# First cross-attention read of a two-layer gated decoder: mask added in PSUM, softmax divided by rows before the turn, and the first six weight transfers sent as two each

## The chip, the cores and the metric

The kernel runs on the 8 cores of one Trainium2 chip. Each core does one of the 8 batch elements (128 tokens of width 256) through both layers; all cores read the same expert weights from memory, and each its own tokens and context. The time is the device time in microseconds of the slowest core. The kernel before takes 150.26 us (median of 3 runs, 150.24 to 150.29).

## The reference, cut to what matters

Everything is float32. Masks, gains and biases arrive as inputs.

```python
x = x + tanh(g_xattn[0]) * xattn0(layernorm(x), ctx, mask)    # this read is what the change touches
x = x + tanh(g_ffn[0])   * moe0(layernorm(x))                 # 8 experts, width 1024, top 2, gelu
x = x + tanh(g_xattn[1]) * xattn1(layernorm(x), ctx, ctx)     # sigmoid scores
x = x + tanh(g_ffn[1])   * moe1(layernorm(x))                 # 64 experts, width 176, top 6, and a shared one, silu

def xattn0(h, ctx, mask):            # h, ctx: 128 x 256 a core; mask: 128 columns, true = kept
    s = h @ ctx.T / sqrt(256)
    s = where(mask, s, -1e30)
    p = softmax(s, axis=-1)
    return p @ ctx if any(mask) else 0
```

## The kernel before, in words

The 8 x 1024 hidden columns of layer 0 are cut into 16 units of 512 (`UNIT`), those of layer 1 into 22 more; a shared expert stands between. For a unit v TensorE does `up(v)` (16 matmul passes per unit in the trace: 4 chunks x 2 halves of the width x 2 passes that a float32 matmul takes), ScalarE the gelu, VectorE and ScalarE split the hidden values and the down weights into a high and a low float32r part, and TensorE does `down0(v)` with 12 matmuls. In layer 0 the order on TensorE is up(v), down0(v-2), written out by hand. VectorE adds an expert's output to x after both its units (`add_expert`, L659, recorded at L661), and the first matmul of expert e >= 2 waits for the add of expert e-2.

**Weights.** SyncE issues all weight transfers in one queue: the tokens (128 KB), `w_first` (up weights of unit 0, 512 KB), and then one transfer a pair (`load_pair`, L213, recorded at L220): pair v holds the up weights of unit v+1 and the down weights of unit v, 8 KB for each of 128 partitions, 1 MB. There are 12 slots (`PAIR_SLOTS`). After 16 pairs come the router weights of layer 1 and the shared expert's up and down weights, then the pairs of layer 1. A pair has one semaphore a slot; `up(v)` waits for pair v-1 whole, and ScalarE's split of the down weights of unit v (`upper_weights`, L474) for pair v whole. VectorE's part of the split is L600.

**The first read.** Its work is a chain over the engines:

- TensorE warms up (`keep_warm`, 8 matmuls of zeros), multiplies the tokens by 1/256 to get the mean (L372), turns the tokens to rows with a matmul by the identity (L376). VectorE subtracts the mean (L688, `xc_t`), and takes the variance of the rows (L594, L595); GpSimd raises it to -1/2 (L241, `rstd`).
- TensorE multiplies the centred tokens with the context: scores (L382). Then it makes the mean of the context (L385), turns the context to rows in bank `ps_a` (L388), and puts the residual into the banks that the read will be added to (L393, L397), and one more matmul of zeros.
- VectorE copies the kept scores over a tile of -1e30 (L694, `masked`), takes the row maximum (L695), makes the bias of the exponential (L697) and a gate for rows with nothing kept (L701). ScalarE first centres the context rows (L520, `ctx_c`), then takes the exponential (L523).
- TensorE turns the probabilities (L400), ScalarE copies them out (L526). Meanwhile VectorE sums the rows (L705), inverts (L706), multiplies by the gate (L707), TensorE spreads that number along rows by turning its broadcast (L403), and VectorE multiplies both (L713, `probs_g`).
- TensorE multiplies by the context (L407, L410), ScalarE copies the result out (L529), and `up(0)` starts. The second norm's statistics are taken beside it, and `up(1)` begins the units proper. From there TensorE has work without a gap until the end of layer 0.

At layer 0's end stand, in this order on VectorE: the split of unit 15's down weights, the add of expert 5, the hidden split of unit 15, the add of expert 6, the split of the shared down weights (L605, which waits for ScalarE's L479 and so for `sh_down_in`), the add of expert 7, the third norm. ScalarE splits unit 16's down weights (L474) ahead of its part of the third norm (L544).

## Time and profile before

| | |
|---|---|
| median of 3 runs | 150.26 us |
| the profiled execution's own time | 150.06 us |
| its span on the slowest core (core 5), and on all cores | 148.3 us; 147.6 to 148.3 us |
| TensorE matmul busy / weight load | 142.9 us (96%) / 136.1 us (92%) |
| VectorE, ScalarE, GpSimd busy | 110.6, 92.1, 5.1 us |
| TensorE's share of the chain that ended last | 95% |
| moved by DMA | 41.74 MB, mean 281 GB/s |

The profile is one execution, recorded on the core that took longest. PE is TensorE's matmul, PEld its weight load, DVE is VectorE, ACT is ScalarE, POOL is GpSimd, SPq the queue of SyncE. Times of rows are from the start of the span. A float32 matmul stands as two passes, and so as x2 in a row. The 1.76 us between the span and the execution's own time lie outside the recorded instructions.

### The profile page before, as it was taken

Reading aid. Unit: us, or ns where it says so; the run is one execution under the profiler, and the core shown is the slowest. Engines: PE = TensorE matmul, PEld = TensorE weight load, DVE = VectorE, ACT = ScalarE, POOL = GpSimd, SP = SyncE. Lnnn points to the kernel's source line nnn. Section 1 sums busy time; section 2 is a strip of 40 time slices with the busy share of each in tenths; the row PEclk is TensorE's granted clock in tenths of the full one; section 3 lists DMA queues with packets and bytes.
Section 4 is the critical chain, followed back from the end, with each engine's and each line's share of the span. In section 5 each row is a group of like instructions: output and inputs, shape, how many; then the busy total and the mean of one; then the engine's idle time right before and its main releaser. Section 6 shows DMA issues by size and latency. Waiting matters only on the chain.

```text
span 148.3 us, 2918 instructions; the slowest of 8 cores (147.6 to 148.3 us)
## 1 busy us (share of the span) xinstructions
PE 142.9 (96%) x1102; PEld 136.1 (92%) x1102; DVE 110.6 (75%) x197; ACT 92.1 (62%) x171; POOL 5.1 (3%) x15
## 2 busy tenths in 40 slices
PE   7979999999999999989999999999999999999992
PEld 8968999989999999977999999999999999999992
DVE  0356999778987777886689987766777776777762
ACT  3037966765856666657669976566666556666330
POOL 2011400000000000000100000000000000000000
PEclk9999999999999999999999999999999999999999
DMA  5999999999999999999999999999999999200001
GB/s 136 257 287 332 296 365 349 327 327 371 320 347 349 336 343 307 338 338 349 345 332 336 356 312 325 298 345 347 345 336 351 349 316 360 93 0 0 0 4 35
DMA packets 6509, 41.74 MB, mean 281 GB/s; under 512 B 728, under 2 KB 1248, under 8 KB 1760
## 3 DMA queue, kind: packets, MB, share of 16 engines
q1 hardware_dynamic: 6336, 41.36, 83.9%
q10 hardware_dynamic: 160, 0.20, 0.4%
q8 instruction: 9, 0.15, 0.4%
q14 instruction: 4, 0.03, 0.1%
HBM read 41.42 MB, written 0.13 MB: 280 GB/s over the span
## 4 chain that ended last, share of the span: by engine, by line
PE 95%; DVE 2%; ACT 1%; issue 1%; DVEq 0%; ACTq 0%
PE ps_up L296 46%; PE ps_o L335 14%; PE ps_o L337 7%; PE ps_o L324 6%; PE ps_o L326 6%; PE ps_o L325 5%; PE ps_up L264 3%; PE ps_up L310 2%; PE ps_m L358 1%; PE ps_up L443 1%; PE ps_o L376 1%; PE ps_a L372 1%; PE ps_o L382 1%; PE ps_up L433 0%; PE ps_up L407 0%
## 5 line engine op out<-in xcount | busy, mean ns | idle before, releaser
L296 PE MATMUL ps_up<-xt,weights_sb 128*128 128x128 f32 x592 | 71.9, 275 | 0.0
L296 PEld LDWEIGHTS ps_up<-xt,weights_sb 128*128 128x128 f32 x592 | 69.1, 192 | 0.9
L600 DVE TENSOR_TENSOR split<-weights_sb,split 128x1024 fp32r<-128x1024 f32 x38 | 46.3, 1219 | 0.0
L474 ACT ACTIVATE split<-weights_sb 128x1024 fp32r<-128x1024 f32 x38 | 40.2, 1062 | 0.9 <-DMA weights_sb<-in_w_pairs 0.9
L335 PE MATMUL ps_o<-split,hid_hi 128*128 128x512 f32 x84 | 32.0, 415 | 0.0
L610 DVE TENSOR_TENSOR hid_lo<-hid,hid_hi 128x512 fp32r<-128x512 f32 (+1 forms) x38 | 26.1, 686 | 1.0 <-ACT hid_hi L484 0.5
L496 ACT ACTIVATE hid<-ps_up,packed 128x128 f32<-128x128 f32 x60 | 17.2, 371 | 14.5 <-PE ps_up L296 14.5
L507 ACT ACTIVATE act_sb<-ps_up 128x512 f32<-128x512 f32 x21 | 12.6, 598 | 18.9 <-PE ps_up L296 18.9
L671 DVE TENSOR_TENSOR hid<-act_sb,comb_t 128x512 f32<-128x512 f32 x21 | 14.5, 692 | 12.6 <-ACT act_sb L507 12.6
L337 PE MATMUL ps_o<-split,hid_lo 128*128 128x256 f32 x84 | 23.5, 280 | 0.0
L324 PE MATMUL ps_o<-split,hid_hi 128*128 128x256 f32 x68 | 20.4, 300 | 0.0
L325 PE MATMUL ps_o<-split,hid_hi 128*128 128x256 f32 x68 | 19.2, 283 | 0.0
L326 PE MATMUL ps_o<-split,hid_lo 128*128 128x256 f32 x68 | 19.2, 283 | 0.0
L335 PEld LDWEIGHTS ps_o<-split,hid_hi 128*128 128x128 f32 x84 | 15.8, 189 | 2.9
L337 PEld LDWEIGHTS ps_o<-split,hid_lo 128*128 128x128 f32 x84 | 15.9, 190 | 0.0
L484 ACT ACTIVATE hid_hi<-hid 128x512 fp32r<-128x512 f32 (+1 forms) x22 | 13.6, 619 | 2.8 <-DVE hid L778 1.3
L324 PEld LDWEIGHTS ps_o<-split,hid_hi 128*128 128x128 f32 x68 | 13.0, 191 | 0.5 <-issue 0.3
L325 PEld LDWEIGHTS ps_o<-split,hid_hi 128*128 128x128 f32 x68 | 13.0, 191 | 0.0
L326 PEld LDWEIGHTS ps_o<-split,hid_lo 128*128 128x128 f32 x68 | 13.0, 191 | 0.0
L618 DVE CAST hid_hi<-hid 128x512 fp32r<-128x512 f32 x16 | 6.8, 425 | 7.1 <-ACT hid L496 3.8
L264 PE MATMUL ps_up<-const-float32-0.0 128*128 128x128 f32 x20 | 4.5, 398 | 0.8 <-PEq L864 0.8
L264 PEld LDWEIGHTS ps_up<-const-float32-0.0 128*128 128x128 f32 x20 | 4.2, 302 | 0.8 <-issue 0.7
(149 smaller groups left out, 85.2 us busy)
## 6 DMA issues: line engine op xcount, KB each, us to landing
weights_sb<-in_w_pairs SPq DMA_DIRECT2D x37, 1024.0 KB, 27.4
sh_up_sb<-in_w_sh_up SPq DMA_DIRECT2D x1, 768.0 KB, 28.9
weights_sb<-in_w_first SPq DMA_DIRECT2D x1, 512.0 KB, 5.9
weights_sb<-in_w_last SPq DMA_DIRECT2D x1, 512.0 KB, 22.2
sh_down_sb<-in_w_sh_down SPq DMA_DIRECT2D x1, 384.0 KB, 27.6
packed<-in_pack ACTq DMA_DIRECT2D x1, 190.0 KB, 3.1
packed<-in_pack SPq DMA_DIRECT2D x1, 128.0 KB, 2.9
out_x<-x_rows SPq DMA_DIRECT2D x1, 128.0 KB, 1.7
```

The source lines that it names most:

```text
L296: m = nc.tensor.matmul(dst[:, c * S:(c + 1) * S], up_of(v)[:, k, c * P:(c + 1) * P], (xr_t if v == 0 else xt)[:, k, :], start=k == 0, stop ...
L324: nc.tensor.matmul(dst, hi, weights[:, 0, cols], start=start and c == 0, stop=False)
L325: nc.tensor.matmul(dst, hi, weights[:, 1, cols], start=False, stop=False)
L326: m = nc.tensor.matmul(dst, lo, weights[:, 0, cols], start=False, stop=stop and c == CHUNKS - 1)
L335: nc.tensor.matmul(dst[:].rearrange("p (h d) -> p h d", h=2), hi, weights[:, :, cols], start=start and c == 0, stop=False)
L337: m = nc.tensor.matmul(dst[:, D:2 * D], lo, weights[:, 0, cols], start=False, stop=stop and c == chunks - 1)
L474: nc.scalar.activation(split[:, v % SPLIT_SLOTS, 0, :], down_of(v), ACT.Copy).then_inc(w_hi, 1)
L484: nc.scalar.activation(hid_hi[:, at % HID_SLOTS, 0:chunks, :], hid[:, at % 2, 0:chunks, :], ACT.Copy).then_inc(hid_hi_done, 1)
L496: m = nc.scalar.activation(hid[:, v % 2, c, :], src, ACT.Gelu_apprx_tanh, bias=packed[:, col:col + 1])
L600: nc.vector.tensor_tensor(split[:, slot, 1, :], down_of(v), split[:, slot, 0, :].bitcast(F32), ALU.subtract).then_inc(w_lo, 1)
L610: nc.vector.tensor_tensor(hid_lo[:, slot, 0:chunks, :], hid[:, at % 2, 0:chunks, :], hid_hi[:, slot, 0:chunks, :].bitcast(F32), ALU.subtra ...
L671: nc.vector.tensor_tensor(hid[:, at % 2], act_sb[:, at % 2], comb1_t[:].unsqueeze(1).broadcast_to([P, CHUNKS, S]), ALU.mult).then_inc(scal ...
```

## The change

**In the first read.** The mask is made a summand, (mask - any kept) x 1e30, on VectorE (L681, L682 of the changed kernel), and TensorE puts it into the scores' bank with a matmul by the identity (L382) ahead of the scores (L386), which are accumulated onto it. ScalarE scales the context by 1/16 for that (`ctx_s`, L514). VectorE takes the maximum from the bank itself (L693). ScalarE's exponential reads the bank, with `rstd` as its scale, and gives the row sums too (L517, `accum_out`). VectorE inverts the sum and multiplies the rows by it (L699, L700, `probs_n`), TensorE turns the result (L403), and VectorE multiplies by the gain while it copies it out (L702). The gain's gate is now made once from the mask (L685). The turned tokens (L379) and context (L389) use the transpose instead of a matmul by the identity; the context rows go to bank `ps_b`, VectorE copies them (L697) before ScalarE centres them (L523), and ScalarE does that after the exponential. GpSimd's multiplication is gone.

**In the transfers.** Pairs 0 to 5 are issued as two transfers each (`APART` = 6), 4 KB a partition: first the up weights of unit v+1 with a semaphore of their own, then the down weights of unit v. `up(1)` to `up(6)` wait for the first half alone. The bytes and their order by pairs stay.

```diff
@@ sync: load_pair
...
                     sp.wait_ge(w_lo, v - PAIR_SLOTS + 1)
-                if v < UNITS - 1:
+                if v < APART:
+                    sp.dma_start(up_of(v + 1).rearrange("p k f -> p (k f)"), w_pairs[v, :, 0:UP]
+                                 ).then_inc(early_up_in[v + 1], 16)
+                    sp.dma_start(down_of(v), w_pairs[v, :, UP:UP + DOWN]).then_inc(pair_in[v], 16)
+                elif v < UNITS - 1:
                     sp.dma_start(weights_sb[:, v % PAIR_SLOTS], w_pairs[v]).then_inc(pair_in[v % PAIR_SLOTS], 16)
                 else:
@@ gpsimd
             root(0)
-            pool.wait_ge(rstd_ready, 1)
-            pool.tensor_scalar(score_scale[:], rstd[:], float(D) ** -0.5, None, ALU.mult).then_inc(scale_ready, 1)
             root(1)
@@ tensor: up(v)
-                if v == 0:
-                    pe.wait_ge(first_up_in, 16)
+                if v <= APART:
+                    pe.wait_ge(early_up_in[v], 16)
                 else:
                     pe.wait_ge(pair_in[(v - 1) % PAIR_SLOTS], 16 * ((v - 1) // PAIR_SLOTS + 1))
                 for c in range(CHUNKS):
@@ tensor: first read
             m.then_inc(mean_done, 1)
             for k in range(KD):
-                m = nc.tensor.matmul(ps_o[1][:, k * P:(k + 1) * P], x_in_t[:, k, :], ident[:], start=k == 0,
-                                     stop=k == KD - 1)
+                m = nc.tensor.transpose(ps_o[1][:, k * P:(k + 1) * P], x_in_t[:, k, :], ident[:])
             m.then_inc(rows_turned, 1)
-            pe.wait_ge(second_in, 16)
+            pe.wait_ge(mask_ready, 1)
+            nc.tensor.matmul(ps_o[0][:, 0:S], ident[:], mask_add[:], start=True, stop=False)
+            pe.wait_ge(ctx_s_ready, 1)
             pe.wait_ge(xc_ready, 1)
             for k in range(KD):
-                m = nc.tensor.matmul(ps_o[0][:, 0:S], xc_t[:, k, :], ctx_t[:, k, :], start=k == 0, stop=k == KD - 1)
+                m = nc.tensor.matmul(ps_o[0][:, 0:S], xc_t[:, k, :], ctx_s[:, k, :], start=False, stop=k == KD - 1)
             m.then_inc(score0_done, 1)
+            for k in range(KD):
+                m = nc.tensor.transpose(ps_b[:, k * P:(k + 1) * P], ctx_t[:, k, :], ident[:])
+            m.then_inc(ctx_turned, 1)
             for k in range(KD):
                 m = nc.tensor.matmul(ps_m[:, 0:1], ctx_t[:, k, :], mean_of[:, 0:1], start=k == 0, stop=k == KD - 1)
             m.then_inc(ctx_mean_done, 1)
-            for k in range(KD):
-                m = nc.tensor.matmul(ps_a[:, k * P:(k + 1) * P], ctx_t[:, k, :], ident[:], start=k == 0,
-                                     stop=k == KD - 1)
-            m.then_inc(ctx_turned, 1)
             for k in range(KD):
                 nc.tensor.matmul(ps_up[k][:, 0:S], ident[:], xc_t[:, k, :], start=True, stop=False)
...
             keep_warm(WARM_SOFTMAX0)
-            pe.wait_ge(probs_ready, 1)
-            nc.tensor.transpose(ps_b[:, 0:S], probs[:, 0:S], ident[:]).then_inc(probs_turned, 1)
-            pe.wait_ge(gain_ready, 1)
-            pe.wait_ge(ctx_low_ready, 1)
-            nc.tensor.transpose(ps_m[:, 0:S], row_gain[:].broadcast_to([P, P]), ident[:]).then_inc(gain_spread, 1)
+            pe.wait_ge(probs_n_ready, 1)
+            nc.tensor.transpose(ps_a[:, 0:S], probs_n[:], ident[:]).then_inc(probs_turned, 1)
             pe.wait_ge(probs_g_ready, 1)
             pe.wait_ge(ctx_c_ready, 1)
             for k in range(KD):
@@ scalar
             act.wait_ge(second_in, 16)
+            nc.scalar.activation(ctx_s[:], ctx_t, ACT.Copy, scale=float(D) ** -0.5).then_inc(ctx_s_ready, 1)
             nc.scalar.activation(tanh_g[:], gains, ACT.Tanh).then_inc(gains_ready, 1)
+            act.wait_ge(max_ready, 1)
+            nc.scalar.activation(probs[:], ps_o[0][:, 0:S], ACT.Exp, bias=neg_max[:], scale=rstd[:],
+                                 accum_out=row_sum[:]).then_inc(probs_ready, 1)
             act.wait_ge(ctx_mean_done, 1)
             nc.scalar.activation(ctx_low[:], ps_m[:, 0:1], ACT.Copy, scale=-1.0).then_inc(ctx_low_ready, 1)
             act.wait_ge(ctx_low_ready, 1)
-            act.wait_ge(ctx_turned, 1)
-            nc.scalar.activation(ctx_c[:], ps_a[:, 0:D], ACT.Identity, bias=ctx_low[:]).then_inc(ctx_c_ready, 1)
-            act.wait_ge(max_ready, 1)
-            act.wait_ge(scale_ready, 1)
-            nc.scalar.activation(probs[:, 0:S], masked[:, 0:S], ACT.Exp, bias=neg_max[:], scale=score_scale[:]
-                                 ).then_inc(probs_ready, 1)
-            act.wait_ge(probs_turned, 1)
-            nc.scalar.activation(probs_t[:], ps_b[:, 0:S], ACT.Copy).then_inc(probs_t_ready, 1)
+            act.wait_ge(ctx_rows_ready, 1)
+            nc.scalar.activation(ctx_c[:], ps_b[:, 0:D], ACT.Identity, bias=ctx_low[:]).then_inc(ctx_c_ready, 1)
             for k in range(KD):
                 act.wait_ge(x_turned, k + 1)
                 nc.scalar.activation(xr_t[:, k, :], ps_up[k][:, 0:S], ACT.Copy).then_inc(x_kept, 1)
@@ vector
-            nc.vector.memset(masked[:, 0:S], NEG)
-            nc.vector.memset(masked[:, S:S + 1], LEAST_MAX)
-            nc.vector.memset(probs[:, S:S + 1], LEAST_SUM)
             nc.vector.memset(pext[0][:], -1.0)
             nc.vector.memset(stats[:, 6:8], 0.0)
             nc.vector.memset(stats[:, 8:9], D * EPS)
             link(nc.vector.memset(pext[1][:], -1.0))
+            dve.wait_ge(second_in, 16)
+            link(nc.vector.tensor_reduce(any_kept[:], mask_sb, AX_X, ALU.max))
+            nc.vector.tensor_scalar(mask_add[:], mask_sb, any_kept[:], FAR, ALU.subtract, ALU.mult
+                                    ).then_inc(mask_ready, 1)
+            dve.wait_ge(gains_ready, 1)
+            link(nc.vector.tensor_tensor(read_gain[:], any_kept[:], tanh_g[:, 0:1], ALU.mult))
             dve.wait_ge(first_in, 16)
             dve.wait_ge(mean_done, 1)
             nc.vector.tensor_tensor(xc_t[:], x_in_t, ps_a[:, 0:S].unsqueeze(1).broadcast_to([P, KD, S]), ALU.subtract
                                     ).then_inc(xc_ready, 1)
             dve.wait_ge(rows_turned, 1)
             statistics(ps_o[1][:, 0:D])
-            dve.wait_ge(second_in, 16)
             dve.wait_ge(score0_done, 1)
-            link(nc.vector.copy_predicated(masked[:, 0:S], mask_sb, ps_o[0][:, 0:S]))
-            link(nc.vector.tensor_reduce(row_max[:], masked[:], AX_X, ALU.max))
+            link(nc.vector.tensor_reduce(row_max[:], ps_o[0][:, 0:S], AX_X, ALU.max))
             dve.wait_ge(rstd_ready, 1)
-            nc.vector.scalar_tensor_tensor(neg_max[:], row_max[:], -float(D) ** -0.5, rstd[:], ALU.mult, ALU.mult
-                                           ).then_inc(max_ready, 1)
-            dve.wait_ge(gains_ready, 1)
-            count_in(nc.vector.tensor_scalar(row_gate[:], row_max[:], LEAST_MAX, tanh_g[:, 0:1], ALU.is_gt, ALU.mult))
-            dve.wait_ge(ctx_c_ready, 1)
-            nc.vector.tensor_copy(ctx_rows[:], ps_a[:, 0:D]).then_inc(ctx_rows_ready, 1)
+            nc.vector.tensor_scalar(neg_max[:], row_max[:], -1.0, rstd[:], ALU.mult, ALU.mult).then_inc(max_ready, 1)
+            dve.wait_ge(ctx_turned, 1)
+            nc.vector.tensor_copy(ctx_rows[:], ps_b[:, 0:D]).then_inc(ctx_rows_ready, 1)
             dve.wait_ge(probs_ready, 1)
-            link(nc.vector.tensor_reduce(row_sum[:], probs[:], AX_X, ALU.add))
             link(nc.vector.reciprocal(row_inv[:], row_sum[:]))
-            nc.vector.tensor_tensor(row_gain[:], row_inv[:], row_gate[:], ALU.mult).then_inc(gain_ready, 1)
-            dve.wait_ge(probs_t_ready, 1)
-            dve.wait_ge(gain_spread, 1)
-            nc.vector.tensor_tensor(probs_g[:], probs_t[:], ps_m[:, 0:S], ALU.mult).then_inc(probs_g_ready, 1)
+            nc.vector.tensor_scalar(probs_n[:], probs[:], row_inv[:], None, ALU.mult).then_inc(probs_n_ready, 1)
+            dve.wait_ge(probs_turned, 1)
+            nc.vector.tensor_scalar(probs_g[:], ps_a[:, 0:S], read_gain[:], None, ALU.mult
+                                    ).then_inc(probs_g_ready, 1)
             dve.wait_ge(read0_done, 1)
             statistics(ps_o[1][:, 0:D])
             count_in(nc.vector.tensor_copy(xs, ps_o[1][:, 0:D]))
```

TensorE's queue from the turned tokens to the read, before:

```order
L376 MATMUL ps_o<-ident,packed 128x128 x2
L382 MATMUL ps_o<-packed,xc_t 128x128 x2
L385 MATMUL ps_m<-mean_of,packed 128x1 x2
L388 MATMUL ps_a<-ident,packed 128x128 x2
L393 MATMUL ps_up<-xc_t,ident 128x128 x2
L397 MATMUL ps_o<-ident,packed 128x128 x2
L264 MATMUL ps_up<-const-float32-0.0 128x128
L400 MATMUL ps_b<-ident,probs 128x128
L403 MATMUL ps_m<-ident,row_gain 128x128
L407 MATMUL ps_up<-probs_g,ctx_c 128x128 x2
```

and in the changed kernel (here a row's count is of instructions as written, not of passes):

```order
L379 MATMUL ps_o<-ident,packed 128x128 x2
L382 MATMUL ps_o<-mask_add,ident 128x128
L386 MATMUL ps_o<-ctx_s,xc_t 128x128 x2
L389 MATMUL ps_b<-ident,packed 128x128 x2
L392 MATMUL ps_m<-mean_of,packed 128x1 x2
L396 MATMUL ps_up<-xc_t,ident 128x128 x2
L400 MATMUL ps_o<-ident,packed 128x128 x2
L267 MATMUL ps_up<-const-float32-0.0 128x128
L403 MATMUL ps_a<-ident,probs_n 128x128
L407 MATMUL ps_up<-probs_g,ctx_c 128x128 x2
```

The mask's matmul stands new between the turned tokens and the scores, the turned context has moved ahead of the context's mean, and one turn is left where two stood before L407.

VectorE's queue over the same stretch, before:

```order
L688 TENSOR_TENSOR xc_t<-packed,ps_a 128x256
L594 BN_STATS stats<-ps_o 128x6
L595 BN_AGGR mean_var<-stats 128x2
L694 COPY_PREDICATED masked<-packed,ps_o 128x128
L695 TENSOR_REDUCE row_max<-masked 128x1
L697 SCALAR_TENSOR_TENSOR neg_max<-row_max,rstd 128x1
L701 TENSOR_SCALAR row_gate<-row_max,tanh_g 128x1
L703 COPY ctx_rows<-ps_a 128x256
L705 TENSOR_REDUCE row_sum<-probs 128x1
L706 RECIPROCAL row_inv<-row_sum 128x1
L707 TENSOR_TENSOR row_gain<-row_inv,row_gate 128x1
L713 TENSOR_TENSOR probs_g<-probs_t,ps_m 128x128
```

and in the changed kernel:

```order
L681 TENSOR_REDUCE any_kept<-packed 128x1
L682 TENSOR_SCALAR mask_add<-packed,any_kept 128x128
L685 TENSOR_TENSOR read_gain<-any_kept,tanh_g 128x1
L688 TENSOR_TENSOR xc_t<-packed,ps_a 128x256
L591 BN_STATS stats<-ps_o 128x6
L592 BN_AGGR mean_var<-stats 128x2
L693 TENSOR_REDUCE row_max<-ps_o 128x1
L695 TENSOR_SCALAR neg_max<-row_max,rstd 128x1
L697 COPY ctx_rows<-ps_b 128x256
L699 RECIPROCAL row_inv<-row_sum 128x1
L700 TENSOR_SCALAR probs_n<-probs,row_inv 128x128
L702 TENSOR_SCALAR probs_g<-ps_a,read_gain 128x128
```

Three instructions on the mask and the gain now stand ahead of `xc_t`; between the scores and the read VectorE has six where it had nine.

## Rows read from the trace of the kernel before

**Rows 1.** The page: busy time by engine; GB/s in 40 slices of the span.
```profile
PE 142.9 (96%) x1102; PEld 136.1 (92%) x1102; DVE 110.6 (75%) x197; ACT 92.1 (62%) x171; POOL 5.1 (3%) x15
...
GB/s 136 257 287 332 296 365 349 327 327 371 320 347 349 336 343 307 338 338 349 345 332 336 356 312 325 298 345 347 345 336 351 349 316 360 93 0 0 0 4 35
```

**Rows 2.** Chain that ended last, core 5, first read: start us, us, what.
```profile
5.37 0.85 PE ps_o L376 x4
6.22 0.83 PE ps_o L382 x4
...
9.27 0.17 DVE row_inv L706
...
9.46 0.17 DVE row_gain L707
...
9.68 0.34 PE ps_m L403
...
10.11 0.30 DVE probs_g L713
...
10.45 0.71 PE ps_up L407 x4
```

**Rows 3.** Timeline, core 5: start us, us, engine, line, op [idle before <-releaser].
```profile
7.08 0.55 POOL L241 TENSOR_TENSOR rstd<-mean_var,minus_half 128x1 f32<-128x1 f32 x1 [5.39 <-DVE mean_var L595]
7.17 0.30 DVE L694 COPY_PREDICATED masked<-packed,ps_o 128x128 f32<-128x128 uint8 x1 [0.24 <-PE ps_o L382]
...
8.43 0.48 ACT L523 ACTIVATE probs<-masked,neg_max,score_scale 128x128 f32<-128x128 f32 x1
```

**Rows 4.** Groups by form, core 5: busy us, mean ns | idle before.
```profile
L631 DVE TENSOR_REDUCE row_max<-ps_o 128x1 f32<-128x64 f32 x1 | 0.2, 226 | 1.1 <-PE ps_o L363 1.1
...
L633 DVE TENSOR_SCALAR neg_max<-row_max,rstd 128x1 f32<-128x1 f32 x1 | 0.2, 214 | 0.0
```

**Rows 5.** Timeline, core 5, second read: a ScalarE operation that gives row sums.
```profile
68.20 0.39 ACT L547 ACTIVATE score<-ps_a 128x256 f32<-128x256 f32 x1 [0.69 <-PE ps_a L436]
68.48 0.20 ACT L547 ACTIVATION_READ_ACCUMULATOR score<-ps_a 128x1 f32 x1
```

**Rows 6.** Chain, core 5: one turn and four passes of up(0) behind it.
```profile
13.01 0.32 PE ps_b L269
13.33 0.45 PE ps_up L296 x4
```

**Rows 7.** All cores: span and granted TensorE clock.
```profile
core 0: 147.6 us, clock 1.000
...
core 2: 147.7 us, clock 0.998
...
core 5: 148.3 us, clock 1.000
```

**Rows 8.** Matmuls on `xt`, cores 0, 2, 5: ns min/median/max; first (up(1)) and last start.
```profile
L296 PE MATMUL ps_up<-xt,weights_sb x592: 270/275/377, 13.3 to 140.3; 128*128 128x128 f32 x198
...
L296 PE MATMUL ps_up<-xt,weights_sb x592: 270/275/377, 12.9 to 140.5; 128*128 128x128 f32 x198
...
L296 PE MATMUL ps_up<-xt,weights_sb x592: 270/275/377, 14.0 to 141.0; 128*128 128x128 f32 x198
```

**Rows 9.** Timeline, core 2, end of layer 0.
```profile
58.75 1.06 ACT L474 ACTIVATE split<-weights_sb 128x1024 fp32r<-128x1024 f32 x1 [0.99 <-DMA weights_sb<-in_w_pairs]
...
60.98 0.48 DVE L661 SCALAR_TENSOR_TENSOR x_rows<-ps_o,comb,x_rows 128x256 f32<-128x256 f32 x1
```

**Rows 10.** Waits on core 2 between 59 and 64 us: total, times, longest.
```profile
PEld ps_o L324 <- DVE x_rows L661: 0.5, 1, 0.5
```

**Rows 11.** Timeline of ScalarE, core 5, end of layer 0 and third norm.
```profile
58.69 1.08 ACT L474 ACTIVATE split<-weights_sb 128x1024 fp32r<-128x1024 f32 x1
...
64.96 1.06 ACT L474 ACTIVATE split<-weights_sb 128x1024 fp32r<-128x1024 f32 x1 [0.88 <-DMA weights_sb<-in_w_pairs]
...
67.11 0.40 ACT L544 ACTIVATE xn<-x_low,rstd 128x128 f32<-128x128 f32 x1 [1.09 <-POOL rstd L241]
```

28 lines of the change are left out of this document (14 added, 14 removed).

## The prediction

> **What bounds the kernel now.** I read the page first. TensorE is busy 96% of the span [rows 1], so what counts is how early its stream of expert work begins, and whether anything it waits for comes late after that. In the page's slices the DMA engines move 300 to 370 GB/s from the sixth slice on, up to about 125 us [rows 1]: the transfers too run without a pause, as a second stream beside TensorE's.
>
> Then the chain of waits. It passes through the first read, and there it hops from engine to engine: the turned tokens and the scores at half pace (0.85 and 0.83 us for four passes each, where four passes later take 0.45 us [rows 2, 6]), then VectorE and ScalarE, a turn of the gain (0.34 us), the product (0.30 us), and the read at 10.45 us [rows 2]. Behind it the order is fixed and TensorE full, so a read that starts earlier moves up(0) and all that follows by as much.
>
> Last the cores against each other, for they hold an experiment already made. On core 0 up(1) starts at 13.3 us, on core 5 at 14.0 us, and core 0's span is 0.7 us shorter: the whole lead arrives [rows 7, 8]. Core 2 starts up(1) at 12.9 us, 1.1 us ahead of core 5, but ends only 0.6 us ahead [rows 7, 8]. Its loss is seen at the end of layer 0: ScalarE waits 0.99 us for pair 15, its split begins at 58.75 us, the add of expert 5 ends at 60.98 + 0.48 = 61.46 us, and TensorE's first down matmul of expert 7 stands 0.5 us for that add [rows 9, 10]. So a lead over core 5 is given in full up to about 0.7 us, and beyond that the weight transfers decide. This is what the forecast turns on, since the result is the slowest core's time.
>
> **The change part by part: the read.** I walk core 5's chain.
>
> - Turned tokens: four passes, 0.85 us [rows 2], become two turns. A turn took 0.32 us, most of it its way through the array, where four passes took 0.45 us [rows 6]; two turns in a row share that way, so I take 0.32 us for both, 0.7 of the four passes, and at the early pace 0.7 x 0.85 = 0.60 us. Bounds 0.32 us (not slowed) and 0.85 us (no gain).
> - Mask's matmul: two passes at that pace, 0.42 us, half of the 0.83 us of four [rows 2]. Together 0.60 + 0.42 - 0.85 = +0.17 us ahead of the scores. A part is covered, as the scores' later passes then fall into the faster pace; I take +0.1 us, bounds -0.2 (all of it under the wait for the centred tokens) and +0.42. Scores end at 7.05 + 0.1 = 7.15 us.
> - Maximum: VectorE's copy started 0.12 us after the scores, at 7.17 [rows 2, 3], so the maximum starts at 7.27. The copy of 0.30 us is gone. A maximum over 64 columns of a bank takes 0.23 us [rows 4]; for 128 I take 0.30 (bounds 0.23 and 0.42, which is an operation over twice the columns at its slowest): 7.57.
> - Bias: 0.03 us hand-over and 0.21 us [rows 4]: 7.81. It needs `rstd`, which ended at 7.63 [rows 3] and now comes earlier by the shorter turn of the tokens; it is not last.
> - Exponential: starts 0.04 us later, 7.85, against 8.43 [rows 3], since the centring of the context no longer stands ahead of it. It takes 0.48 us [rows 3]. The row sums end 0.09 us behind such an operation (68.68 against 68.59 [rows 5]): 8.42. Bounds for that addition 0 and 0.20, the whole row. VectorE's row sum goes.
> - Inverse and rows divided: start 0.03 later, 8.45; 0.19 us from an inverse to the next operation (9.27 to 9.46 [rows 2]); 0.29 for 128 columns, as the 0.30 of the product [rows 2]: 8.93.
> - Turn, gain, read: 0.05 us to TensorE, as before L403; 0.43 us from a turn's start to the product's (9.68 to 10.11); 0.34 us from there to the read (10.11 to 10.45 [rows 2]): 8.98 + 0.43 + 0.34 = 9.75 us.
>
> So the read starts 10.45 - 9.75 = 0.70 us earlier. With the bounds of all these terms: 0.3 to 1.0 us.
>
> Beside that chain: VectorE's three operations on mask and gain, ScalarE's scaled context and tanh come when the second transfer has landed, before the mean is done on core 5; on a core where that transfer lands late they hold up the centring by some 0.2 us, and such cores are not the slowest. The copy of the context rows (0.42 us by its like before) fits between the bias and the inverse only just: 7.81 to 8.25, the inverse starts at 8.45. ScalarE's centring follows the exponential, 8.4 to 9.1 with the small negation, and the read needs it at 9.75. GpSimd's multiplication was on no path. TensorE's fillers between scores and turn lose two passes' worth and gain nothing.
>
> **The change part by part: the transfers.** Six more issues on SyncE, which has nothing else to do, and more issues than the queue takes at once; later ones then stand behind earlier ones, as now. Order and bytes stay. What it gives: up weights come half a transfer earlier. TensorE does not wait for any of them on core 5 now; its shorter read brings that need 0.7 us forward and the split brings the landing about 1.5 us forward, so no new wait. By itself: 0 us. What it costs: rows of 4 KB instead of 8. In the slices with the small first transfers the rate is 257 and 287 GB/s, against some 340 later [rows 1]. If all 6.3 MB of the split pairs went at 287 instead of 340 that would be 22.0 - 18.5 = 3.4 us of later landing for every pair after; if 4 KB rows cost nothing, 0. The low slices are also the start of the stream, so I take 0.2 us, near the low end.
>
> The Trainium skill, DMA: Bandwidth & Descriptors, under Rules for kernel authors, asks for at least 1 MiB in each DMA; the six split pairs go below that, the third rival says what it would do here. Its table concerns a transfer that stands alone, and in these slices many stand queued behind each other.
>
> **Sum.** Core 5: 148.3 - 0.70 = 147.6 us. Its ScalarE split of unit 15 began at 58.69 without a wait [rows 11] and would now begin at 57.99; the split of unit 16 already waits for its pair and ends at 64.96 + 1.06 = 66.02 us, and the next work of ScalarE was at 67.11 [rows 11], now 66.41: still clear by 0.4 us. Core 2 was already held by pair 15, so its read's gain is worth nothing: 147.7 + 0.2 = 147.9 us, and it or a core like it becomes the slowest. Landings differ between executions, so I take the middle of 147.6 and 147.9, 147.75. That is 148.3 - 147.75 = 0.55 us less than the profiled execution's span; its own time of 150.06 us becomes 149.5, and the median, which was 0.2 us above the profiled execution, 150.26 - 0.55 = 149.7 us.
>
> **The rivals.**
>
> 1. The lead arrives whole: the late pair on core 2 was that execution's chance. For: core 0 kept all of its 0.7 us. Against: core 2, and on core 5 the reserve of 0.4 us. 150.26 - 0.75 = 149.5 us, to 149.3 at the read's upper bound.
> 2. The transfers take nearly all of it: whichever core has the latest pair 15 ends where it ends now or some tenths later, about 148.1 us instead of 147.9. For: rows 9 and 10. Against: 0.4 us of delay is needed. 150.26 - 0.2 = 150.1 us: no difference that can be told.
> 3. The split transfers go at the rate of the early slices, for all six pairs: everything lands up to 3.4 us later. Core 2 is held in full: 147.7 + 3.4 = 151.1 us of span, 3.5 over the forecast of 147.6 for core 5. It turns into a loss as soon as landings are later by 148.3 - 147.7 = 0.6 us. For: the low slices. Against: they are the start of all queues on all cores. At half that rate's penalty: 149.4 us of span, 151.4 us of time.
> 4. TensorE stays at its early pace for longer. Its granted clock reads 1.000 on core 5 [rows 7], yet four passes took 0.85 us at 5.4 us and 0.45 us at 13.3 us [rows 2, 6], which is the ratio of its two levels, 1.2 and 2.4 GHz; ahead of the rise the engine had run matmuls without a pause from its start. Two turns now stand in that run. If the rise comes only after up(0), the passes of the turns, the read and up(0)'s 16 cost about 0.1 us each more: 4 + 2 + 16 + the turn, some 2.3 us, less the 0.7: 150.26 + 1.6 = 151.9 us. For: the early part is the only place where cores differ in pace. Against: the turns are 0.6 us among 5 us of ordinary matmuls. The Trainium skill, TensorE: Matmul & The Clock Gate, Part 4 (PE-mode transpose), says that turns do not count as activity the way matmuls do; by that rule this rival is the one that would come true, and the rows show turns only where ordinary matmuls surround them.
>
> **How the numbers follow.** Forecast (0.4 to 0.7 us faster) 0.47; rival 1 0.22; rival 2 0.17; rival 3 0.07; rival 4 0.05; 0.02 for that the kernel turns out otherwise. A measurement of this kernel tells 0.2%, 0.3 us, from no change, so below 149.96 is faster. Forecast and rival 1 lie there, and a part of rival 2: 0.72. Between 149.96 and 150.56: the rest of rival 2 and the weak ends of 3 and 4: 0.17. Slower: 0.11. The range reaches from rival 1's 149.3 to rival 2's 150.1 and a little over: 149.3 to 150.2.
>
> **What would show each step.** In the changed profile on the slowest core: the read's first matmul 0.6 to 0.8 us earlier; the exponential starting within 0.1 us of 7.85 and its sum at 8.4; one turn; no wait of the read for the centred context; scores at most 0.2 us later. Cores 0 and 2 no longer ahead of core 5 by as much; ScalarE's waits for pairs present on more cores, and at the end of layer 0 a wait of TensorE for the add of expert 5 on the core that ends last. The forecast is wrong if up(1) starts less than 0.5 us earlier, if any up(v) waits for its half, or if pair 15 lands over 0.6 us later than now.

## The result: slower by 2.6%, and the profile after

The changed kernel takes 154.36 us (median of 6 runs, 153.26 to 169.84), the kernel before, run beside it, 150.19 us (150.08 to 150.29). The ratio is 1.0256, with a 95% interval of 1.023 to 1.0282. The prediction was 149.7 us, 149.3 to 150.2: wrong in size and in sign. (The 169.84 us is one execution in which two cores were granted 0.857 of TensorE's clock; it isn't in the ratio.)

The profiled execution took 154.77 us. Spans and granted clocks of the cores of the changed kernel, to be held against [rows 7]:

```profile
core 0: 148.8 us, clock 1.000
core 1: 149.0 us, clock 1.000
core 2: 152.1 us, clock 0.989
core 3: 152.9 us, clock 0.989
core 4: 149.8 us, clock 1.000
core 5: 150.2 us, clock 1.000
core 6: 150.4 us, clock 1.000
core 7: 151.4 us, clock 1.000
```

Before, all cores lay within 147.6 to 148.3 us. Now they are 4.1 us apart. Every core's instructions are the same, so what has come apart is something that the cores don't have alike: when data arrives and, on cores 2 and 3, the granted clock. The page of the changed kernel (core 3, the slowest):

```profile
PE 144.9 (95%) x1099; PEld 136.7 (89%) x1099; DVE 111.1 (73%) x194; ACT 92.7 (61%) x172; POOL 4.9 (3%) x14
...
PEclk9999999999999999997799999999999999999999
...
GB/s 119 156 304 341 292 203 327 344 317 352 341 326 354 349 330 324 344 348 334 367 332 356 330 339 347 343 334 339 341 304 319 332 349 305 42 0 0 0 4 34
DMA packets 7374, 41.75 MB, mean 273 GB/s; under 512 B 824, under 2 KB 1344, under 8 KB 3392
...
PE 67%; DMA 18%; SPq 7%; DVE 3%; ACT 1%; issue 1%; POOL 0%; DVEq 0%; POOLq 0%
PE ps_up L299 33%; DMA sh_down_sb<-in_w_sh_down 18%; PE ps_o L338 13%; PE ps_o L340 7%; SPq L234 6%; PE ps_up L267 2%; PE ps_up L313 2%; PE ps_o L327 1%; PE ps_o L329 1%; PE ps_o L328 1%; SPq L225 1%; PE ps_m L361 1%; PE ps_up L443 1%; PE ps_a L375 1%; PE ps_a L436 1%
```

Three things are to be seen. In the GB/s row the second slice has 156 where [rows 1] has 257, and the sixth 203 where [rows 1] has 365; from the seventh on the rows are alike. In the row of shares by line 18% of the chain that ended last is the arrival of `sh_down_sb`, the shared expert's down weights, the last transfer that layer 0 needs. And in the clock row two slices in the middle stand at 7.

The two dips are not an idle queue. Core 3 in stretches, first of the kernel before, then of the changed kernel (columns: stretch, its length, busy time and count of each engine, granted clock, busy share of the DMA engines, GB/s):

```profile
16.00:20.00 4.00, 4.00 (x35) 3.85 (x34) 3.83 (x11) 4.00 (x11) 1.75 (x1) 1.00 1.04 330
20.00:24.00 4.00, 4.00 (x37) 4.00 (x36) 3.81 (x13) 2.13 (x6) 0.00 (x0) 1.00 0.98 344
```

```profile
6.00:8.00 2.00, 2.00 (x17) 1.88 (x17) 1.44 (x6) 0.24 (x1) 0.55 (x1) 1.00 0.71 143
...
16.00:20.00 4.00, 4.00 (x35) 3.85 (x35) 3.78 (x14) 3.40 (x8) 1.59 (x1) 1.00 1.02 288
20.00:24.00 4.00, 4.00 (x37) 3.98 (x37) 3.79 (x7) 2.52 (x7) 0.00 (x0) 1.00 0.95 202
...
66.00:70.00 4.00, 2.20 (x17) 1.95 (x16) 1.98 (x4) 2.65 (x3) 0.00 (x0) 1.00 1.02 349
70.00:74.00 4.00, 3.82 (x14) 2.68 (x13) 2.48 (x5) 2.23 (x7) 0.55 (x1) 0.62 0.96 330
```

From 20 to 24 us the DMA engines are busy for 0.95 of the time and move 202 GB/s, where before, busy for 0.98 of it, they moved 344. The same bytes take the engines longer. (The share counts a packet whole in the stretch in which it starts, so the 0.71 at 6 to 8 us is too low: with each packet's time laid where it was spent, the mean over the cores is 0.91 there, and before 0.97.) The transfers run without a pause to the end, so what is lost stays lost: pair 5, the last that is split, lands at 29.5 us in the mean over the cores instead of 26.5, pair 15 at 60.9 instead of 58.0. Worked out from the landing records of all cores, `sh_down_sb` has landed whole at 65.4 us in the mean (64.1 to 67.0), before at 61.6 us (61.3 to 62.2), and its first and its last of 16 shares lie 4.5 us apart instead of 2.0.

How that reaches the end is told by the chain of waits on core 3 (start us, us, what):

```profile
27.30 1.64 SPq L225
...
29.77 9.01 SPq L234
38.83 28.15 DMA sh_down_sb<-in_w_sh_down
67.00 0.85 ACT sh_split L479
67.94 0.96 DVE sh_split L602
68.90 0.41 DVE x_rows L658
69.33 0.44 DVE stats L591
```

and TensorE's wait behind it (timeline, core 3):

```profile
69.35 0.70 PE L429 MATMUL ps_m<-x_rows,ident 128*128 128x256 f32 x2 [1.80 <-DVE x_rows L658]
```

`sh_down_sb` lands at 67.0 us, ScalarE and VectorE split it, and only then comes the add of the last expert (L658), for VectorE takes them in this order. TensorE, which needs the finished rows, stands for 1.8 us. The add of the last expert started at 65.22 us on core 5 before and starts at 68.82 us here: 3.6 us later. From there to the end of the span it was 148.3 - 65.2 = 83.1 us and is 152.9 - 68.8 = 84.1 us. This last 1.0 us goes with the clock: behind the stand, 70 to 74 us, the granted clock was 0.62. Core 2, where the clock fell too, has 84.1 us from its last add to its end; the six cores where it did not fall have 82.8 to 83.3 us. 3.6 + 1.0 = 4.6 us is the difference between the two spans.

The read, on the other hand, was the better for the change. Core 5 of the changed kernel (timeline: start us, us, engine, line, op [idle before <-releaser]), to be held against [rows 2, 3]:

```profile
5.44 0.30 PEld L382 LDWEIGHTS ps_o<-mask_add,ident 128*128 128x128 f32 x2 [0.39 <-DVE mask_add L682]
...
6.06 0.68 PE L386 MATMUL ps_o<-ctx_s,xc_t 128*128 128x128 f32 x4
6.64 0.55 POOL L246 TENSOR_TENSOR rstd<-mean_var,minus_half 128x1 f32<-128x1 f32 x1 [4.94 <-DVE mean_var L592]
6.78 0.29 DVE L693 TENSOR_REDUCE row_max<-ps_o 128x1 f32<-128x128 f32 x1 [0.29 <-PE ps_o L386]
7.30 0.21 DVE L695 TENSOR_SCALAR neg_max<-row_max,rstd 128x1 f32<-128x1 f32 x1 [0.23 <-POOL rstd L246]
7.55 0.46 ACT L517 ACTIVATE probs<-ps_o,neg_max,rstd 128x128 f32<-128x128 f32 x1 [2.33 <-DVE neg_max L695]
7.91 0.19 ACT L517 ACTIVATION_READ_ACCUMULATOR probs<-ps_o,neg_max,rstd 128x1 f32 x1
8.13 0.16 DVE L699 RECIPROCAL row_inv<-row_sum 128x1 f32<-128x1 f32 x1 [0.28 <-ACT probs L517]
...
8.33 0.29 DVE L700 TENSOR_SCALAR probs_n<-probs,row_inv 128x128 f32<-128x128 f32 x1
...
8.67 0.33 PE L403 MATMUL ps_a<-ident,probs_n 128*128 128x128 f32 x1
9.04 0.35 DVE L702 TENSOR_SCALAR probs_g<-ps_a,read_gain 128x128 f32<-128x128 f32 x1 [0.42 <-PE ps_a L403]
...
9.44 0.71 PE L407 MATMUL ps_up<-probs_g,ctx_c 128*128 128x128 f32 x4 [0.44 <-DVE probs_g L702]
```

The read's first matmul starts at 9.44 us instead of 10.45, and up(1) starts between 12.4 and 13.2 us on all cores instead of 12.9 to 14.0 [rows 8]. A part of core 5's 1.0 us is chance. Its TensorE came to the faster pace earlier in this execution than in the one before, as the four passes of the tokens' mean show, ahead of anything that the change touches on TensorE (timelines of core 5, before and changed):

```profile
4.31 1.06 PE L372 MATMUL ps_a<-packed,mean_of 128*128 128x128 f32 x4
4.39 0.68 PE L375 MATMUL ps_a<-packed,mean_of 128*128 128x128 f32 x4
```

In the mean over the cores the read starts at 9.35 us instead of 10.07, 0.72 us earlier. Cores at like pace say nearly the same: where those passes took 1.06 us (core 6 in both) 10.15 and 9.47 us, where they took 0.68 and 0.69 us (core 0 before, core 7 changed) 9.77 and 9.11 us.

### The profile page after: what moved, and what is told of

It is laid out like the page before. It is cut to its first block, busy times and chain, and to the rows that moved or that the text cites. A ratio compares the mean times of both kernels' runs of the same rounds, so it can differ in the third digit from the quotient of the medians.

```text
span 152.9 us, 2912 instructions; the slowest of 8 cores (148.8 to 152.9 us)
## 1 busy us (share of the span) xinstructions
PE 144.9 (95%) x1099; PEld 136.7 (89%) x1099; DVE 111.1 (73%) x194; ACT 92.7 (61%) x172; POOL 4.9 (3%) x14
## 4 chain that ended last, share of the span: by engine, by line
PE 67%; DMA 18%; SPq 7%; DVE 3%; ACT 1%; issue 1%; POOL 0%; DVEq 0%; POOLq 0%
PE ps_up L299 33%; DMA sh_down_sb<-in_w_sh_down 18%; PE ps_o L338 13%; PE ps_o L340 7%; SPq L234 6%; PE ps_up L267 2%; PE ps_up L313 2%; PE ps_o L327 1%; PE ps_o L329 1%; PE ps_o L328 1%; SPq L225 1%; PE ps_m L361 1%; PE ps_up L443 1%; PE ps_a L375 1%; PE ps_a L436 1%
## 5 line engine op out<-in xcount | busy, mean ns | idle before, releaser
L327 PEld LDWEIGHTS ps_o<-split,hid_hi 128*128 128x128 f32 x68 | 12.9, 190 | 1.9 <-DVE x_rows L658 1.3
L329 PEld LDWEIGHTS ps_o<-split,hid_lo 128*128 128x128 f32 x68 | 12.9, 190 | 0.0
```

The source lines that it names most:

```text
L327: nc.tensor.matmul(dst, hi, weights[:, 0, cols], start=start and c == 0, stop=False)
L329: m = nc.tensor.matmul(dst, lo, weights[:, 0, cols], start=False, stop=stop and c == CHUNKS - 1)
```

## The experiments

My theory after this: the split of the transfers is the whole loss, the read a gain. Rivals: the read's order costs too; and within the split, that it is (a) the greater number of transfers, (b) rows of 4 KB, (c) the holes between them, or (d) the way in which two transfers share one stretch.

The runs e1 to e16 were made on chips that granted TensorE's clock at only 0.91 to 0.97 on most cores, for the kernel before as well. There TensorE is later and late data costs it less, so these times are held only against the kernel before that ran beside them on the same chip, or core by core at equal granted clock, and what they tell best is when data lands. For the times of e1 to e9 and e14 there is no ratio with an interval, as their dies ran at unequal clocks in most executions, and nothing is concluded from them by themselves. Where an expectation names times near 150 us, that is for the full clock, which only e17 and e18 met on all cores. "Landing" is that of `sh_down_sb`, the mean over the cores. It is 61.6 us in the kernel before and 65.4 us in the changed kernel. Those two were not profiled beside the experiments, so the nearer measure is the kernel with the changed read and whole pairs that ran on the same chip (e1, e5, e9, e13, e17):

| whole pairs, changed read | how much later the others beside it landed (us) |
|---|---|
| e1: 61.5 us | e2 3.4; e3 1.0; e4 0.3 |
| e5: 61.8 us | e6 0.8; e7 1.6; e8 9.3 |
| e9: 61.8 us | e11 3.6; e12 0.1 |
| e13: 61.4 us | e14 3.0; e15 0.9; e16 4.4 |
| e17: 63.2 us | e18 3.7 |

Each landing is of one execution. The first four runs of that kernel, 61.4 to 61.8 us, show what a difference of 0.4 us is worth.

### The read alone, the split alone

e1, e5, e9 and e13 are one kernel, the changed one with whole pairs:

```
-APART = 6
+APART = 0
```

> The changed first read with every pair sent whole, as before. Theory A (the loss is made by the split transfers alone): pairs land as before, sh_down at 61.3 to 62.3 us, the read's first matmul at about 9.5 us, and the time is 149.4 to 149.8 us, ratio 0.995 to 0.998. Rival B (the earlier read itself makes the transfers late, since TensorE, ScalarE and VectorE then draw on memory earlier): landings 2 us or more later as in the changed kernel, 153 us or more.

> The same kernel as in the first experiment: the changed read, every pair whole. There the TensorE clock was granted at 0.93 to 0.96 for all kernels, before included, so that TensorE was slow enough to hide late transfers; this run is for the time at full clock. Landings as before (sh_down at about 61.5 us). Theory A: 149.3 to 149.8 us, ratio 0.994 to 0.998, the read 0.7 to 1.0 us earlier and a part of it lost to pair 15. Rival (the lead is eaten by the transfers whole): within 0.2% of before.

> The changed read with whole pairs once more, beside the two reordered kernels of this call, since both runs so far fell on chips that granted TensorE 0.91 to 0.96 of its clock. At full clock 149.3 to 149.8 us (ratio 0.994 to 0.998); where the clock is granted at 0.93 again, a ratio of 0.993 to 0.997, as in the first two.

> The changed read with whole pair transfers. My theory, that the split of the transfers is the cause of the whole loss and the read by itself a gain: sh_down lands at about 61.7 us as in the kernel before, and where TensorE is granted full clock the time is 149.1 to 149.6 us beside some 150.2 of the kernel before (at equal granted clock about 1 us shorter per core). The rival, that the changed read also costs time at full clock that slow TensorE hid: 150.2 us or more.

Measured: landing 61.5, 61.8, 61.8 and 61.4 us; times 157.86, 158.73, 156.64 and 155.99 us beside 158.39, 159.78, 156.97 and 156.65 us of the kernel before. e13, with 10 runs, has a ratio of 0.9963 (0.9943 to 0.9983). Cores at equal granted clock are about 0.9 us shorter than those of the kernel before: at 0.94 the medians are 153.3 and 154.1 us, at 0.96 151.2 and 152.1 us, at 0.98 149.2 and 150.1 us. So without the split the landing is what it was, and the read's lead arrives whole, while TensorE is slow.

e2 and e14 are the kernel before with the split only:

```
+                if v < APART:
+                    sp.dma_start(up_of(v + 1).rearrange("p k f -> p (k f)"), w_pairs[v, :, 0:UP]
+                                 ).then_inc(early_up_in[v + 1], 16)
+                    sp.dma_start(down_of(v), w_pairs[v, :, UP:UP + DOWN]).then_inc(pair_in[v], 16)
```

> The read of before with the first six pairs sent as two transfers each. Theory A: the loss is here whole, sh_down lands 3 to 5 us later than before (64 to 67 us), and as the read is not earlier either the time is 153.5 to 155 us, ratio 1.022 to 1.032. Rival B: within 0.3 us of before.

> The kernel before with the first six pair transfers as two each. My theory: sh_down lands some 3.3 us later than before, and at full clock, where TensorE reaches the end of layer 0 earliest, the time is 153.5 to 155.5 us, as late as the changed kernel or later, since it lacks the read's gain. The rival, that the loss needs the earlier read as well: under 152 us at full clock. Where the granted clock is 0.93 to 0.96 again: within 1 us of the kernel before.

Measured: landing 64.9 and 64.4 us, 3.4 and 3.0 us later than with whole pairs on the same chip; times 158.91 beside 158.39 us, and 156.5 beside 156.65 us. The lateness is the split's own: it needs nothing of the changed read. With a TensorE as slow as this it costs next to nothing, so on such a chip alone the split looks harmless. The GB/s row of e2, and under it that of e1:

```profile
GB/s 119 169 333 372 161 315 378 304 324 334 345 357 332 343 338 322 360 345 345 343 336 364 338 345 345 340 343 349 311 307 319 361 313 63 0 0 0 0 0 34
```

```profile
GB/s 121 221 321 315 300 355 357 321 347 353 328 340 364 334 325 339 347 355 345 343 326 345 330 315 315 336 347 326 340 362 338 328 289 3 4 0 0 0 0 34
```

Both dips of the changed kernel are in e2 (169 and 161), and neither is in e1 (221 and 300).

### What it is about the split

Every kernel of this group has the changed read and changes only where the first six pairs lie in memory and how they are fetched. Copies of them in another layout are given as a further input, so they also lie elsewhere in memory.

e3, e6 and e15: two transfers, but each half a region of 512 KB of its own, without holes.

```
-                    sp.dma_start(down_of(v), w_pairs[v, :, UP:UP + DOWN]).then_inc(pair_in[v], 16)
+                    sp.dma_start(down_of(v), w_half[v, 1]).then_inc(pair_in[v], 16)
```

> The changed kernel, with the halves of the first six pairs laid out in memory as 512 KB regions without gaps, so that a transfer reads every byte of its region; still twelve transfers with rows of 4 KB. Theory A1 (the gap of 4 KB between the rows that one transfer reads is what slows it): loss gone, 149.4 to 149.9 us. Rival A2 (rows of 4 KB are slow wherever they lie): as the changed kernel, 153.5 to 155 us. Rival A3 (the number of transfers in the queue): also 153.5 to 155 us.

> The changed kernel with halves in regions without gaps, for its time at full clock. In the first run of it sh_down landed at 62.5 us in the mean over the cores, 1.0 us after that of whole pairs and 2.9 before that of the changed kernel. Theory A1 (gaps are most of it, the number of transfers the rest): landing again 62.3 to 63 us, and a time between: 150.0 to 151.2 us, ratio 0.999 to 1.007. If gaps do not matter at full clock: 153.5 us and more.

> The changed kernel with each half in a contiguous region of its own. Landing of sh_down about 62.5 us, 0.9 after the kernel before. My theory (the loss follows the landing): at full clock 149.6 to 150.6 us, so that nearly all of the 4 us loss goes with the layout of the halves. The rival (two transfers a pair cost the time in whatever layout): 152 us or more.

Measured: landing 62.5, 62.6 and 62.3 us; times 157.89 beside 158.39, 158.93 beside 159.78, 155.82 beside 156.65 us (ratio 0.9955, 0.9915 to 0.9996). As many transfers and as short rows as in the changed kernel, and about three quarters of the lateness are gone: 0.8 to 1.0 us are left. No run of it fell on a full clock, so the time that e15's text names for it was not tried.

e4: one transfer a pair, from those two regions, so 256 rows of 4 KB.

```
+                    sp.dma_start(weights_sb[:, v].rearrange("p (h f) -> p h f", h=2),
+                                 w_half[v].rearrange("h p f -> p h f")).then_inc(pair_in[v], 16)
```

> The changed kernel, but each of the first six pairs is one transfer again, of 256 rows of 4 KB taken from two regions, one semaphore a pair. Rival A2 (4 KB rows slow in themselves): 153 to 155 us. Rival A3 (number of transfers): loss gone, 149.4 to 149.9 us. Theory A1 (gaps): no gaps inside a region, loss gone too; together with e3 it tells A1 from A3.

Measured: landing 61.8 us, 157.84 beside 158.39 us. Rows of 4 KB cost 0.3 us for all six pairs beside e1, which is within the spread of that kernel.

e12: one transfer a pair, rows of 8 KB that lie 16 KB apart.

```
+                    sp.dma_start(weights_sb[:, v], w_spaced[v, :, 0:UP + DOWN]).then_inc(pair_in[v], 16)
```

> The changed read; the first six pairs are one transfer each with rows of 8 KB, but the rows lie 16 KB apart in memory. Only the gap is changed against read-only. If gaps cost whatever the row's length: sh_down 2 us or more later than 61.6 us; if a gap costs only where it comes with rows of 4 KB or with two transfers in turn over the same stretch of memory: 61.3 to 62 us and the time of e9.

Measured: landing 61.9 us; 156.18 beside 156.97 us, ratio 0.9979 (0.9917 to 1.0042). Beside e9 that is 0.1 us: holes by themselves, between rows of 8 KB, cost nothing that can be told.

e7: the changed kernel's two strided halves, with a row pitch of 8.25 KB instead of 8.

```
-                    sp.dma_start(down_of(v), w_pairs[v, :, UP:UP + DOWN]).then_inc(pair_in[v], 16)
+                    sp.dma_start(down_of(v), w_padded[v, :, UP:UP + DOWN]).then_inc(pair_in[v], 16)
```

> The changed kernel, but its first six pairs lie in memory with 256 bytes between partitions' rows, so that a half is read as 4 KB rows every 8.25 KB instead of every 8 KB. Theory A1a (a pitch of a power of two puts all rows of a transfer on a part of the memory): the padding spreads them, sh_down at about 62.5 us, time 150.0 to 151.2 us. Theory A1b (leaving out half of what is passed over costs, whatever the pitch): sh_down at 64.5 to 66 us, time 153 to 155 us.

Measured: landing 63.4 us, 159.28 beside 159.78 us. Padding alone takes back about half of the lateness (61.6, 63.4, 65.4; the changed kernel itself was not run on this chip). The Trainium skill, DMA: Bandwidth & Descriptors, under Latency and other measured facts, tells of a row pitch at a large power of two that lowers the rate and of padding that restores it, for pitches from 512 KiB up; here padding helps at a pitch of 8 KB, and restores only a part. A power of two as pitch doesn't do it alone: e12's rows of 8 KB lie 16 KB apart and land in time.

e8: two transfers of 64 partitions each, with whole rows of 8 KB.

```
+                    sp.dma_start(weights_sb[0:64, v], w_pairs[v, 0:64]).then_inc(early_up_in[v + 1], 16)
+                    sp.dma_start(weights_sb[64:P, v], w_pairs[v, 64:P]).then_inc(pair_in[v], 16)
```

> The changed kernel, but a pair is halved by partitions: two transfers of 64 partitions with rows of 8 KB, each reading 512 KB without gaps; both halves are waited for. Twelve transfers as in the changed kernel. If the number of transfers costs (the rest of 1.0 us in e3 against e1): sh_down at 62.3 to 63 us, 150.0 to 151.2 us. If the rest in e3 was the 4 KB rows: as whole pairs, 61.5 us and 149.3 to 149.8 us.

Measured: landing 71.1 us, 166.01 beside 159.78 us. As long as these transfers last, the rate is flat:

```profile
GB/s 123 231 224 222 222 220 224 214 274 425 351 328 332 326 351 308 363 343 326 341 355 318 359 341 341 339 339 345 349 339 330 300 301 128 4 0 0 0 0 32
```

The Trainium skill, same page, Rules for kernel authors, says of two transfers to disjoint halves of the partitions not to bother, since they serialize. Here they do worse than that: 222 GB/s against some 320, a third of the rate lost.

So of the 3.8 us, 0.8 to 1.0 go with twelve transfers of 4 KB rows instead of six of 8 KB (e3, e6, e15); short rows by themselves (e4) and holes by themselves (e12) are within the spread. The other 2.9 us or so come only with the changed kernel's own pattern, and padding takes back about 2.0 of them. That pattern has two things at once: rows of 4 KB with holes of 4 KB, and a second transfer that fetches those holes right behind. No run has one without the other (halves with holes that nobody fetches), so which of the two it is stays open. Which part of the memory it is that does this, I could not see in any run.

### Is it VectorE's order

At the end of layer 0 VectorE splits arriving weights before it adds an expert. e10 (read alone), e11 and e16 (the changed kernel) put the add first:

```
                 split_hidden0(v)
+                if v >= 2 * PER_EXPERT0 and v % PER_EXPERT0 == 0:
+                    add_expert(v // PER_EXPERT0 - 2)
                 for u in split_in(v):
...
             add_expert(E0 - 2)
-            lower_shared()
             add_expert(E0 - 1)
 
             statistics(xs)
...
             statistics(ps_m[:, 0:D])
+            lower_shared()
```

> Whole pairs, and VectorE's order changed at two places: the add of an expert stands ahead of the split of the next pair's down weights, and the split of the shared down weights stands behind the fourth norm's statistics instead of ahead of the add of expert 7. Late pair 15 and late shared weights then hold up no add. If what is left of the gain in read-only is lost to those two waits: 0.2 to 0.6 us faster than e9 at full clock, 149.0 to 149.3 us; if not, equal to e9.

> The changed kernel with the same reordering of VectorE. Theory of the path (late landing of the shared down weights and of pair 15 reaches the time through VectorE's order at the end of layer 0): most of the loss is gone in spite of landings as late as in the changed kernel (sh_down at 64 to 67 us): 150.5 to 152 us at full clock instead of 153.3 to 154.8. Rival (any late pair stops TensorE's up(v) directly): 153 us and more.

> The changed kernel with VectorE's add of an expert ahead of the lowering of the next arriving weights at the end of layer 0. The theory that the lateness reaches TensorE through VectorE's order: at full clock 1 to 2 us under the changed kernel's 154.4, so 152.4 to 153.4. The rival, that it reaches TensorE through the landings themselves (up(7), sh_down): 154 or more. sh_down lands at about 65.3 us either way.

Measured: e10 156.29 beside 156.97 us (ratio 0.995, 0.991 to 0.999), no better than e9 and e13 without it. e11 156.7 beside 156.97 us (1.0001, 0.9958 to 1.0043), e16 156.57 beside 156.65 us (1.0005, 0.9972 to 1.0038), landings 65.3 and 65.8 us. Eight cores of e11 and e16 were granted the full clock; their median span is 150.4 us, and that of the changed kernel's 39 cores at full clock is 150.4 us too. So on these cores the order is not where the time is lost. On core 0 of e11, at full clock, TensorE waits for the last add no longer than in the kernel before (0.6 us), but its up matmuls wait 0.8 us for pairs and its down matmuls 0.4 us for `hid_lo`. These are eight cores, on a chip whose other cores were slower; at full clock on all cores the reordering was not run.

### At full clock

> The changed read with whole pair transfers. Where cores are granted the full clock: spans of 147.2 to 147.6 us (before: 147.6 to 148.3), a time of 149.1 to 149.8. Otherwise some 0.9 us under the kernel before at equal granted clock. The rival, a read that gains nothing once TensorE is fast: 147.9 or more at full clock.

Measured: 150.88 us (median of 10 runs) beside 150.93 us (13 runs), ratio 1.0008, 0.9979 to 1.0038. My expectation of 149.1 to 149.8 us was wrong: the rival hit. The read still starts its matmuls at 9.47 us on core 7, the slowest. But see that core at the end of layer 0:

```profile
59.92 1.06 ACT L474 ACTIVATE split<-weights_sb 128x1024 fp32r<-128x1024 f32 x1 [1.29 <-DMA weights_sb<-in_w_pairs]
61.02 1.23 DVE L597 TENSOR_TENSOR split<-weights_sb,split 128x1024 fp32r<-128x1024 f32 x1 [1.09 <-ACT split L474]
62.16 0.48 DVE L658 SCALAR_TENSOR_TENSOR x_rows<-ps_o,comb,x_rows 128x256 f32<-128x256 f32 x1
...
62.70 0.38 PE L327 MATMUL ps_o<-split,hid_hi 128*128 128x256 f32 x1 [1.43 <-DVE x_rows L658]
```

ScalarE waits 1.29 us for pair 15, and TensorE 1.43 us for what comes of it. This is the wait that [rows 9, 10] showed on core 2 alone, with 0.5 us at the weight load and 0.3 us at the matmul; it is there now at the matmul on seven of the eight cores, with 0.7 to 1.7 us. The lead is spent on standing: the median core at full clock is 148.2 us, in the kernel before on this chip 148.4. But the transfers too are slower on this chip. The landing is 63.2 us, where the same kernel had 61.4 to 61.8 on the others, and the kernel before takes 150.93 us and not 150.19. So this run doesn't tell a fast TensorE from late data. Four cores that were granted the full clock in e5 and e13 took 146.9 to 147.5 us, which hints that with the earlier landing the lead can arrive at full clock too; no run has both on all cores.

> The kernel before with the first six pair transfers as two each. Where cores are granted the full clock: spans of 149.5 to 152.5 us, some 2.5 us over the kernel before in the median, and a time over 153. Where the granted clock is 0.96 or less: within 0.5 us of the kernel before. The rival, that the transfers' lateness costs the time only together with the changed read: under 149 at full clock.

Measured: 155.5 us (4 runs) beside 150.93 us, ratio 1.0305, 1.0277 to 1.0333. Landing 66.9 us against 63.2 of e17 on the same chip: 3.7 us. Spans 150.3 to 153.6 us in the profiled execution; the median core at full clock is 151.9 us, in the kernel before 148.4: 3.5 us, more than the 2.5 that I had expected. What TensorE waits for on core 2, the slowest, between 10 and 72 us (total, times, longest):

```profile
PE ps_up L301 <- DMA weights_sb<-in_w_pairs: 2.3, 2, 2.0
...
PE ps_o L329 <- DVE x_rows L666: 1.9, 2, 1.4
```

The up matmuls wait for pairs directly, for 2.3 us (2.0 of it at 35.9 us, for pair 6, the first whole one behind the split ones), and the down matmuls for adds. The last add starts at 70.51 us there, and from it to the end of the span it is again 83.1 us. So the split by itself makes the loss, at full clock, without the changed read and without a fall of the clock (1.000 on that core).

Of the kernels that ran at full clock on all cores none beats the one before. With a TensorE held at 0.94 to 0.96 the changed read with whole pairs does, by 0.4% (e13).

## Why the prediction was wrong, point by point

- **What bounds the kernel**: right. TensorE is full, the transfers are a second stream, and core 2 [rows 9, 10] was the first sign that they decide at the end of layer 0.
- **The read, 0.70 us on core 5** (bounds 0.3 to 1.0): the term was right to about 0.1 us; that core 5 itself shows 1.0 us is in part chance. Steps by their starts, forecast and measured: maximum 7.27 and 6.78, exponential 7.85 and 7.55, inverse 8.45 and 8.13, turn 8.98 and 8.67, read 9.75 and 9.44 us. From the exponential on every step is as forecast to 0.02 us. The difference lies ahead of it: I had the scores begin at 6.39 us (6.22 of [rows 2] and 0.17) and end at 7.15; they began at 6.06 and ended at 6.74. The two turns took 0.38 us where I charged 0.60, the mask's passes 0.49 where I charged 0.42. The rest is the faster pace, which had set in before them in this execution, and not by the change. At like pace the read gained 0.66 to 0.68 us, and 0.82 where the pace rose as late as on core 5 before (10.45 us; 9.63 on core 2 of e1), in the mean over the cores 0.72. And one step turned out otherwise: I wrote that `rstd` is not last; the bias waited 0.23 us for it.
- **Cost of the split transfers, 0.2 us**: this is the step that failed. Its landing came 3.8 us later. I had written both ends, 0 and 3.4 us, and chose near the low one because the low slices of [rows 1] are also the start of the stream. That reason was good for what it speaks of: short rows cost 0.3 us at most in six pairs (e4). What it leaves out is that two transfers over halves of the same rows are another pattern of access than one over whole rows, and another number of transfers. No row of the trace of before shows that pattern, so the value should have stayed near the middle of its bounds, and rival 3 should have had far more than 0.07.
- **"No new wait" for up weights**: wrong. Splitting was to bring up(v) about 1.5 us forward. In the mean over the cores the up weights landed 0.4 us earlier for up(1), 1.0 for up(2) and up(3), alike for up(4), and 1.0 and 1.2 us later for up(5) and up(6). The first whole pair behind them landed at 32.8 us instead of 29.5, and it is there that TensorE waits longest: up(7), 1.0 us on core 3, 1.5 us on core 7.
- **The sum, 0.55 us of gain**: missed at full clock on e17's chip even with whole pairs, where the ratio is 1.0008; where the weights land as early as in [rows 9] it was not tried at full clock. I counted 0.4 us of reserve on core 5 and let core 2 be alone without any; e17 had the wait on seven cores. (I also read core 2's wait as 0.5 us of TensorE; that is the weight load's, and the matmul stood 0.3 us.) That is rival 2, the transfers taking nearly all (0.17), and its mechanism and place were right, on a chip where `sh_down_sb` lands some 1.6 us later.
- **Rival 1**, the lead arriving whole, came true where TensorE was slow (e1, e5, e9, e13), and not in e17 at full clock.
- **Rival 3**, the one that came true: right in that the split transfers go slower and all behind them lands late, with 3.4 us against 2.9 for pair 15 and 3.8 for `sh_down_sb`. Its reason was not: short rows at a steady 287 GB/s are not what the runs show, but two dips to 156 and 203 GB/s with 292 to 341 between them. Its spans of 151.1 us were too low. It counted pair 15 alone. Behind it `sh_down_sb` lands later still on the worst core (67.0 us, its shares 4.9 us apart), and on cores 2 and 3 the stand was followed by 4 us at a lower granted clock (0.62 on core 3), another 1.0 us. I priced the wait, and no fall of the clock. That the stand made it fall is not shown: it is likely from its place right behind, but two cores of e17 fell as far (0.989 over the run) with whole pairs, and none of e18 did in its three executions at full clock, with stands up to 2.0 us in the one that was profiled.
- **Rival 4**, turns of TensorE that delay its clock: did not come. The four passes of the scores, behind the two turns, took 0.68 us on all eight cores (at 6.06 us on core 5), where before they took 0.9 us and more on cores 3 and 5, and the granted clock from 6 us on was 1.00. So what the Trainium skill says in TensorE: Matmul & The Clock Gate, Part 4 (PE-mode transpose), that turns do not count as activity the way matmuls do, made no difference that this trace shows.
- **What was to show it**: of the signs that I named for a wrong forecast, two appeared: a wait of up(v), and pair 15 over 0.6 us later (2.9). The one on up(1) did not: it started 1.0 us earlier on core 5.

## What to carry to other kernels

Once TensorE and the weight stream are both full, ask of every change to a transfer what it does to the stream's rate, not when its first bytes arrive: the split bought at most 1.0 us for three halves and paid with some 3 to 4 us for everything behind it. A shorter start is worth only what the stream behind it leaves: look on every core, not on the slowest only, for the first place where an engine waits for data, for that core shows what the others come to. And try such a change at the full clock: with TensorE at 0.93 to 0.96 of it the split alone cost nothing that could be told (e2, e14), at full clock 3%. Where cores differ in when their clock rises, compare means over the cores or cores at like pace, not the slowest core with the slowest: core 5 alone made a gain of 0.7 us look like 1.0.
